# Cross-attention with four score banks, one key projection per batch, and another order of the weighted sum

### Which function is being tuned?

```python
x = x + xattn(layernorm(x), ctx_1024, wq, wk, wv, wo, rel_bias)   # 128 batches, T = 32, S = 257, D = 256
x = x + pooled_attention(layernorm(x), ...)
x = x + ffn_8_experts_top2(layernorm(x), ...)

def xattn(q, ctx, wq, wk, wv, wo, rel_bias):
    q, k, v = heads(q @ wq), heads(ctx @ wk), heads(ctx @ wv)
    weights = softmax(einsum('bhtd,bhsd->bhts', q, k) + bias, axis=-1)
    return merge(einsum('bhts,bhsd->bhtd', weights, v)) @ wo
```

### What does the change do?

All four score groups have banks of their own, and the scores of a batch are issued as two alternating pairs. To free the banks, the keys have one bank (two halves of 256 columns), the values one, and the weighted sum shares the bank of the first transposes, so turn n waits until keep_attn has read the sum of n-1 (s_added). Key 256 is projected once for all batches in the stage before, and GpSimd copies its column into each batch's keys within masked_q. TensorE's order becomes: scores n, weigh n-1, keys n+1, values n+1, turn n. On ScalarE the high part of the context of n+2 moves from the head of the step to behind the high part of the keys of n+1; on VectorE keep_attn of n-1 comes behind the low part of the keys of n+1. GpSimd's order stays masked_q n, low_ctx n+2, weigh_last n-1.

```diff
 # GpSimd, masked_q(n, k)
+                pool.tensor_copy(kT_parts[:, :, k % 2, :, S - 1], m["klast"][:, :, :, bass.ds(n, 1)].squeeze(3)).then_inc(s_klast, 1)
                 pool.wait_ge(s_qf, 2 * CH * (n + 1))
                 alone(pool, m)
                 pool.tensor_tensor(qbd[1][:, k % 2], qf[:], qbd[0][:, k % 2].bitcast(F32), ALU.subtract).then_inc(s_qbd, 1)
 # TensorE, scores
-                for side_by_side in (groups[0:2], groups[2:]):
+                pe.wait_ge(s_qbd, n + 1)
+                pe.wait_ge(s_klast, n + 1)
+                pe.wait_ge(s_kk, n + 1)
+                after(pe, s_biased, GROUPS * n)
+                for pair in range(GROUPS // 2):
                     for i, (a, b) in enumerate(EXACT):
-                        for g in side_by_side:
+                        for g in (2 * pair, 2 * pair + 1):
 # TensorE, turn
                 for c in range(SC):
                     after(pe, s_ptk[c], n)
+                    if c == 0:
+                        after(pe, s_added, n)
 # TensorE, weigh
-                after(pe, s_added, n)
 # TensorE, step
-                    scores(j, k, range(GROUPS - 1))
-                    if more:
-                        keys(j, k + 1, 0)
+                    scores(j, k)
                     if not (isinstance(j, int) and j == 0 and k == 0):
                         weigh(j - 1 if k == 0 else j, (k - 1) % RING)
-                    scores(j, k, range(GROUPS - 1, GROUPS))
                     if more:
-                        keys(j, k + 1, 1)
+                        keys(j, k + 1)
                         values(j, k + 1)
                     turn(j, k)
 # ScalarE, step
-                    if not (last and k >= RING - 2):
-                        high_ctx(j, k + 2)
                     after(act, s_ptmm[1], n - 1)
                     after(act, s_last, n - 1)
                     after(act, s_rinv, n - 1)
-                    exps(n, k, range(GROUPS - 1))
+                    exps(n, k, range(GROUPS))
                     if more:
-                        high_k(n + 1, k + 1, 0)
-                        high_k(n + 1, k + 1, 1)
-                    exps(n, k, range(GROUPS - 1, GROUPS))
+                        high_k(n + 1, k + 1)
+                    if not (last and k >= RING - 2):
+                        high_ctx(j, k + 2)
                     if more:
                         keep_v(n + 1, k + 1)
 # VectorE, step
-                    biased(n, k, range(GROUPS - 1))
+                    biased(n, k, range(GROUPS))
                     if more:
-                        low_k(n + 1, k + 1, 0)
+                        low_k(n + 1, k + 1)
                     if not (isinstance(j, int) and j == 0 and k == 0):
                         keep_attn(n - 1, k - 1)
-                    biased(n, k, range(GROUPS - 1, GROUPS))
-                    if more:
-                        low_k(n + 1, k + 1, 1)
```

More of the change, by code:

```diff
@@ L38 @@
 SP2 = S + S % 2
+SK = SC * P
 GT = 4
@@ L92, in load_context @@
 def load_context(eng, d, m, n, k):
-    eng.dma_start(m["ctxT"][:, k, :, 0:S],
-                  d["ctxT"].rearrange("(c p) b s -> p c b s", p=P)[:, :, bass.ds(n, 1), :]).then_inc(m["s_ctx"][k], 16)
+    eng.dma_start(m["ctxT"][:, k, :, :],
+                  d["ctxT"].rearrange("(c p) b s -> p c b s", p=P)[:, :, bass.ds(n, 1), 0:SK]).then_inc(m["s_ctx"][k], 16)
 def load_expert(eng, d, m, e):
@@ L141, in project_queries @@
         pvl = ctx.enter_context(nc.psum_tensor("pvl", [B, 512], F32))
+        pkl = ctx.enter_context(nc.psum_tensor("pkl", [P, 512], F32))
         s_x = [sem("x_loaded_first"), sem("x_loaded_second"), sem("x_loaded_rest")]
@@ L147, in project_queries @@
         s_stats, s_mv, s_ve, s_rstd, s_xn = sem("q_stats"), sem("q_mv"), sem("q_ve"), sem("q_rstd"), sem("q_xn")
-        s_wh, s_w, s_pad = sem("wq_high"), sem("wq_split"), sem("padding_zeroed")
+        s_wh, s_w = sem("wq_high"), sem("wq_split")
+        s_klmm, s_klh, s_klk = sem("klast_mm"), sem("klast_high"), sem("klast_split")
         s_xTmm, s_xTh, s_xTk, s_qmm, s_qk = (sem(n) for n in ("q_xT_mm", "q_xT_high", "q_xT_split", "q_mm", "q_kept"))
@@ L164, in _ @@
             sp.dma_start(m["x"][:, 2 * GT:TILES, :], x[:, 2 * GT:TILES, :]).then_inc(s_x[2], 16)
-            sp.wait_ge(s_pad, 1)
             for k in range(RING):
@@ L238, in group @@
                     normed(c + 1)
-            dve.memset(m["ctxT"][:, :, :, S:SP2], 0.0).then_inc(s_pad, 1)
             statistics(0)
@@ L248, in _ @@
             dve.tensor_copy(vlast[:], pvl[:, 0:D].rearrange("b (g h e) -> b h g e", g=GROUPS, h=HPG)).then_inc(s_vlk, 1)
+            dve.wait_ge(s_klh, 1)
+            dve.tensor_tensor(m["klast"][:, 1], pkl[:, 0:CH * B].rearrange("p (c b) -> p c b", c=CH),
+                              m["klast"][:, 0].bitcast(F32), ALU.subtract).then_inc(s_klk, 1)
             peeled(dve, NGRP, group)
@@ L254, in _ @@
             act.copy(wqs[0][:], wq[:]).then_inc(s_wh, 1)
+            act.wait_ge(s_klmm, 1)
+            act.copy(m["klast"][:, 0], pkl[:, 0:CH * B].rearrange("p (c b) -> p c b", c=CH)).then_inc(s_klh, 1)
             def group(c):
@@ L274, in _ @@
             mm.then_inc(s_vl, 1)
+            for half in range(CH):
+                for c in range(CH):
+                    mm = pe.matmul(pkl[:, B * half:B * (half + 1)], m["wk"][:, c, P * half:P * (half + 1)],
+                                   ctxlast[:, c, :], start=(c == 0), stop=(c == CH - 1))
+            mm.then_inc(s_klmm, 1)
             ident = m["const"][:, C_IDENT:C_IDENT + P]
@@ L310, in cross_attention @@
         raw = m["ctxT"]
-        ctxT = split("ctxT", [P, 2, CH, SP2])
+        ctxT = split("ctxT", [P, 2, CH, SK])
         zeros = sb("zero_rows", [P, D])
@@ L314, in cross_attention @@
         qbd = split("qbd", [P, 2, CH, HPG, T])
-        kT = split("kT", [P, 2, CH, SP2])
+        kT_parts = sb("kT", [P, 2, 2, CH, SP2], F32R)
+        kT = [kT_parts[:, part] for part in range(2)]
         v = m["w3"][:, 0:2 * SC * D].rearrange("p (u c d) -> p u c d", u=2, c=SC)
-        sc = sb("sc", [P, 2, GROUPS, S])
+        sc = m["spare"][:, 0:2 * GROUPS * S].rearrange("p (u g s) -> p u g s", u=2, g=GROUPS)
         nmax = sb("nmax", [P, 2, GROUPS])
@@ L326, in bank @@
             return ctx.enter_context(nc.psum_tensor(name, [P, 512], F32))
-        pkv = [bank("pkv0"), bank("pkv1")]
-        psc = [bank("psc0"), bank("psc1"), bank("psc2")]
+        pk, pv = bank("pk"), bank("pv")
+        psc = [bank(f"psc{g}") for g in range(GROUPS)]
         ppt = [bank("ppt0"), bank("ppt1")]
-        ppv = bank("ppv")
+        ppv = ppt[0]
         s_ctx = m["s_ctx"]
@@ L336, in cross_attention @@
         s_qf, s_qbd = sem("masked_q"), sem("qbd_ready")
-        s_kh = [sem("k0_high"), sem("k1_high")]
-        s_kmm = [sem("k0_mm"), sem("k1_mm")]
-        s_kk = [sem("k0_kept"), sem("k1_kept")]
+        s_kpad, s_klast = sem("key_padding_zeroed"), sem("last_key_placed")
+        s_kmm, s_kh, s_kk = sem("k_mm"), sem("k_high"), sem("k_kept")
         s_vmm, s_vk = sem("v_mm"), sem("v_kept")
@@ L419, in _, with keys @@
             ident = m["const"][:, C_IDENT:C_IDENT + P]
-            def keys(j, k, half):
+            def keys(j, k):
                 n = RING * j + k
[L424 to L430, removed]
+                pe.wait_ge(s_cl, n + 1)
+                after(pe, s_kk, n)
+                for half in range(CH):
+                    for ch in range(CH):
+                        mm = exact3(pe, pk[:, SK * half:SK * (half + 1)], [w[:, ch, P * half:P * (half + 1)] for w in wk],
+                                    [c[:, k % 2, ch, :] for c in ctxT], ch == 0, ch == CH - 1)
+                mm.then_inc(s_kmm, 1)
@@ L432, in values @@
             def values(j, k):
                 n = RING * j + k
-                pe.wait_ge(s_kk[0], n + 1)
+                after(pe, s_vk, n)
                 for c in range(SC):
                     for ch in range(CH):
-                        mm = exact3(pe, pkv[k % 2][:, D * c:D * (c + 1)], [x[:, k % 2, ch, P * c:P * (c + 1)] for x in ctxT],
+                        mm = exact3(pe, pv[:, D * c:D * (c + 1)], [x[:, k % 2, ch, P * c:P * (c + 1)] for x in ctxT],
                                     [w[:, ch, :] for w in wv], ch == 0, ch == CH - 1)
@@ L439, in values, with scores @@
                 mm.then_inc(s_vmm, 1)
-            def scores(j, k, groups):
+            def scores(j, k):
                 n = RING * j + k
[L445 to L451, removed]
-                for side_by_side in (groups[0:2], groups[2:]):
+                pe.wait_ge(s_qbd, n + 1)
[3 more added lines that the diff above has]
+                for pair in range(GROUPS // 2):
@@ L453, in scores @@
                     for i, (a, b) in enumerate(EXACT):
-                        for g in side_by_side:
+                        for g in (2 * pair, 2 * pair + 1):
                             r = GD * (g % 2)
```

(29 more changed lines are left out.)

### What did one profiled run look like?

The page is one execution under the profiler, slowest core; times in us unless marked ns, Lnnn a source line. Parts: engine busy times, 40 slices in busy tenths (PEclk is TensorE's granted clock), DMA queues, the critical chain, the costliest instruction groups (busy, mean ns, idle before and its releaser), DMA issues. The chain is left out here.

```text
span 2079.6 us, 46343 instructions
## 1 busy us (share of the span) xinstructions
PE 1892.4 (91%) x12828; PEld 1661.9 (80%) x12829; DVE 1104.2 (53%) x3355; ACT 909.7 (44%) x2260; POOL 838.1 (40%) x1151
## 2 busy tenths in 40 slices
PE   6799999999999999999878995299999999999980
PEld 4799999999999999999645653288888888888870
DVE  6465556665566555666347887533333333333334
ACT  2466655566666665556344443222222222222220
POOL 1355555555555555555223555344043043031406
PEclk9999999999999999999778986599999999999995
DMA  6311111111111111111100011322020220201205
GB/s 188 83 48 47 41 47 51 47 47 41 47 47 47 41 47 47 51 45 49 61 1 13 28 40 49 119 94 88 28 88 28 88 88 28 88 26 49 86 26 157
DMA packets 91393, 121.33 MB, mean 58 GB/s; under 512 B 8944, under 2 KB 80800, under 8 KB 91232
## 3 DMA queue, kind: packets, MB, share of 16 engines
q1 hardware_dynamic: 78112, 78.45, 12.9%
q0 software_dynamic: 12672, 41.95, 5.9%
q10 hardware_dynamic: 576, 0.52, 0.1%
HBM read 88.24 MB, written 32.66 MB: 58 GB/s over the span
## 5 line engine op out<-in xcount | busy, mean ns | idle before, releaser
L375 POOL TENSOR_TENSOR ctxT_lo<-ctxT_all,ctxT_hi 128x516 fp32r<-128x516 f32 x128 | 166.3, 1299 | 445.5 <-ACT ctxT_hi L519 445.5
L535 ACT ACTIVATE pr<-sc,nmax 128x257 f32<-128x257 f32 x512 | 256.9, 503 | 85.2 <-DVE nmax L600 79.7
L483 PE MATMUL ppv<-rows 128*128 128x64 f32 x2048 | 244.2, 273 | 0.8 <-ACT rows L557 0.8
L483 PEld LDWEIGHTS ppv<-rows 128*128 128x128 f32 x2048 | 241.2, 193 | 1.2 <-ACT rows L557 1.0
L88 PE MATMUL p<-w_hi,xT_hi 128*128 x568 | 235.3, 414 | 1.3 <-DVE xT_lo L1458 1.3
L88 PE MATMUL p<-w_hi,xT_lo 128*128 x568 | 224.2, 395 | 0.0
L88 PE MATMUL p<-w_lo,xT_hi 128*128 x568 | 223.1, 393 | 0.0
L600 DVE CUSTOM_DVE_ANT_0 sc<-psc,negbias_all 128x257 f32<-128x257 f32 x512 | 204.4, 425 | 23.7 <-PE psc L456 2.5
L1474 DVE TENSOR_TENSOR h<-g,p 128x512 f32<-128x512 f32 x142 | 97.7, 688 | 213.5 <-PE p L88 213.5
L525 ACT CAST kT_hi<-pkv 128x258 fp32r<-128x258 f32 x256 | 92.9, 363 | 248.5 <-PE pkv L88 248.5
L575 DVE TENSOR_TENSOR kT_lo<-pkv,kT_hi 128x258 fp32r<-128x258 f32 x256 | 109.0, 426 | 153.1 <-ACT kT_hi L525 152.6
(11 more groups left out here) (200 smaller groups left out, 4814.9 us busy)
## 6 DMA issues: line engine op xcount, KB each, us to landing
ctxT_all<-in_ctxT SPq DMA_DIRECT2D x128, 257.0 KB, 2.8
rows<-in_w POOLq DMA_DIRECT2D x24, 1024.0 KB, 8.0
ys_scratch<-zero_rows SPq DMA_DIRECT2D x32, 288.0 KB, 3.2
xt<-xs_scratch SPq DMA_DIRECT2D x71, 128.0 KB, 2.0
ys_scratch<-ysb SPq DMA_DIRECT2D x71, 128.0 KB, 1.7
attn_all<-vlast_scratch SPq DMA_DIRECT2D x4, 1024.0 KB, 14.3
out_x<-x_all SPq DMA_DIRECT2D x8, 512.0 KB, 3.1
x_all<-in_x SPq DMA_DIRECT2D x1, 3072.0 KB, 14.7
```

Source lines behind the costliest of these rows:

```text
L375: pool.tensor_tensor(ctxT[1][:, k % 2], raw[:, k % RING], ctxT[0][:, k % 2].bitcast(F32), ALU.subtract).then_inc(s_cl, 1)
L483: mm = pe.matmul(ppv[:, GD * g:GD * (g + 1)], prT[:, c, g, :], v[:, k % 2, c, GD * g:GD * (g + 1)], start=(c == 0), stop=(c == SC - 1))
L535: act.activation(pr[:, k % 2, g, :], sc[:, k % 2, g, :], ACT.Exp, bias=nmax[:, k % 2, g:g + 1], scale=-1.0, accum_out=rsum[:, k % 2, g:g + ...
```

### How long did it take before?

| | |
|---|---|
| median of 3 runs | 2085.97 us (2085.1 to 2086.38) |
| span of the profiled execution | 2079.6 us |
| TensorE busy, 200 to 1000 us | 800.0 of 800 us, granted clock 1.00 |
| one batch, from the lone score group (start 502.02) to the next one (509.36) | 7.34 us |
| VectorE, ScalarE, GpSimd busy, 400 to 600 us | 120.35, 120.27, 101.07 of 200 us |
| weigh, 16 matmuls, from its start to the next work of TensorE | 1.82 us |
| turn, 8 transposes, the same | 0.97 us |
| ScalarE: high part of the context (128x516), of a key half (128x258), copy of 128x512 from PSUM | 0.64, 0.35 to 0.38, 0.59 us |
| VectorE: low part of a key half, copy of 128x512, four adds of keep_attn | 0.43, 0.69, 0.92 us |
| GpSimd waits for the high part of the context | 417.6 us in 122 waits, 100 to 1000 us |

### What was predicted before the run?

It took TensorE as the pace before, and after the change a loop through ScalarE and GpSimd of 9.94 us a batch. The loop's 330 us gave 2416 us, the low clock's 64 us made 2480 us, range 2385 to 2620.

### Did it help?

Change in run time: +29.8%.

The changed kernel takes 2705.56 us (2703.13 to 2707.43) against 2085.97 us before: 1.298 times as long, 95% interval 1.296 to 1.300. It loses 620 us, all in the attention stage: from the first to the last batch the mean distance of two batches was 7.32 us and is 12.20 us, and 127 x 4.88 us is 620 us.

What follows compares the result with a forecast made beforehand.

Steps and rivals of the forecast that it cites:

- the direction: Whole kernel: slower, at 0.96, against same at 0.01 and faster at 0.03.
- Who paces the stage: Attention stage before the change: TensorE busy throughout 200 to 1000 us, 7.34 us a batch, other engines idle 40% or more.
- What the change saves: TensorE's scores: two pairs fit in the 0.92 us of three groups, so its own work falls to about 6.7 us a batch.
- The loop: Attention stage, keys through ScalarE and GpSimd to the next scores: 9.94 us a batch, 2.6 us lost, times 127 is 330 us.
- The stall ahead of the turn: TensorE in the attention stage: idles about 2.7 us before each turn.
- The clock: TensorE in the attention stage: stalls lower the granted clock, about half the batches lose some 1 us, 64 us more.
- The 1 us: Attention stage: loss assumed for each batch hit by the low clock; 1.4 us in all batches would give about 2600 us.
- the term: Low-clock addition for the attention stage, forecast at 64 us.
- the sum: Whole kernel: 2416 us with the longer loop, 2480 us with the low clock added.

### Why the prediction missed the time though it had the direction

**Main cause.** The change put ScalarE's high part of the context of batch n+2 behind the high part of the keys of batch n+1. GpSimd works in a fixed order (low part of the context, last key, masked queries), so the weighted sum of batch n-1, the turn that waits for it, and the scores of the next batch then had to wait for those keys. With this one move undone the kernel takes 2148.22 us instead of 2705.56. Of the 620 us that the whole change costs, about 300 are the longer loop itself and about 319 the low clock that its stall brings about.

**Who paces the stage: right.** Before, TensorE was busy in all of the 600 us from 200 to 800 and a batch took 7.32 us. In the changed kernel it became the waiting engine, idle in 23% of them.

**What the change saves: right.** I said that four paired score groups fit in the 0.92 us of three, so that TensorE's own work falls from 7.3 to 6.7 us. With the context and the adds of the weighted sum (keep_attn) in their old places a batch took 6.65 us and the kernel 1998.32 us, 0.959 times the kernel before (0.957 to 0.961). The Trainium skill, page "TensorE: Matmul & The Clock Gate", section "Part 3: Packing small matmuls — row/col tiling", says that matmuls which need only a part of the array's rows can run in it at the same time. The trace agrees: the four groups, twelve matmuls on half the rows, took 0.91 us, where twelve starts 0.12 us apart would take 1.44.

**The loop: right, and close in size.** The loop is: keys, high and low part of the context, last key, masked queries, scores, weighted sum, and keys again. I added it up to 9.94 us a batch. At full clock it was 9.72 us, and 9.75 us where extra matmuls filled the stall. (9.72 - 7.32) x 127 is 305 us, where I had 330. Two things hold back the next scores, the masked queries and the turn ahead of them, and the order of these two came out the other way: I had the queries ready 5.65 us behind the keys and the turn done at 5.2, and measured were 5.35 and 5.48. The stall ahead of the turn, which I had put at 2.7 us, was 2.8 us.

**The clock: the step that failed.** I saw that the clock might fall in the stall, and took it as half the batches losing 1 us, 64 us in all. It cost about 319 us: with 22 useless matmuls a batch in the stall, all waits unchanged, the kernel took 2386.32 us instead of 2705.56, at a granted clock of 1.00 instead of 0.75. Both factors were too small, the loss above all. Three batches of five ran low, and each lost 4.3 us. The 1 us rested on no row. The fall of the clock that I had gone by, in the query stage of the kernel before, is a short one, 3.4 us from 23.8 to 27.2 us (granted clock third from the end):

```profile
23.00:24.00 1.00, 0.28 (x1) 0.28 (x2) 1.00 (x4) 0.00 (x0) 0.52 (x1) 0.89 0.00 0
...
27.00:28.00 1.00, 1.00 (x6) 0.81 (x5) 0.09 (x1) 0.35 (x1) 0.83 (x1) 0.91 0.12 32
```

In the attention stage of the changed kernel 74 of 77 spells lasted 10.2 us. The work of TensorE on the loop (turn, scores, weighted sum and keys) is 5.3 us at full clock; in a low batch nearly all of it ran at 0.50 and took 9.5 us, 1.8 times as long. With that loss, 4.2 us a batch, in half of 127 batches, the term is 267 us and the sum about 2680. The mechanism was on the table; the size was guessed, not worked out from the TensorE work in the loop.

The Trainium skill, page "TensorE: Matmul & The Clock Gate", section "HAM oscillation — how this bites in real kernels", describes a loop whose wait in each tile lets the next tile start at the low clock, every time. The trace agrees in kind, but here only three rounds of five ran low. The stalls differ too: those that the Trainium skill describes are waits for DMA, some 3 to 5 us long, and these are waits for VectorE of 2.8 us.

**The rest of the change.** VectorE's adds of the weighted sum (keep_attn) now stand behind its low part of the keys, which is a second, smaller fault. They hold the transposes of the turn, since the bank of these now carries the weighted sum. With the context in its old place this still cost 150 us (2148.22 us against 1998.32 with the adds in their old place too), with the clock at 1.00.

### What carries over to other kernels?

An instruction that is moved on an engine with idle time moves everything behind it on the engines that wait for it, in their fixed orders: follow each from its new releaser around to the busiest engine, and see whether a batch ahead has become a batch behind. Where the busiest engine, here TensorE, stalls in each round of a loop, price two cases: the loop at full clock, and the loop with all its TensorE work at the low clock, which took 1.8 times as long here. Here the two were 9.7 and 14 us a batch, and three rounds of five took the second. Where the loop can't be made shorter at once, work that fills the stall can pay: here 22 useless matmuls a batch gave back 319 us, though the kernel stayed 300 us slower than the one before. A bank that is shared to make room ties its next user to the last reader's place in that engine's order; put that reader first.

### What did the runs show of the hardware?

A fall of the granted clock (1.00 to 0.50, 2.4 to 1.2 GHz) outlasted its cause by far. In the changed kernel it came in a stall of 2.8 us and stayed 10.2 us, in 74 of 77 cases, although TensorE was busy for 9.4 us of it in the spell from 803.6 to 813.8 us. The same stall let the clock fall in three batches of five, in a fixed order. How long it stayed low differed: 3.4 us in the query stage of the kernel before, behind a stall of 2.1 us, and 6.8 us in 81 of 87 cases where GpSimd weighed the last key ahead of the low part of the context.

At the clock of 0.50 the work of TensorE took less than twice the time: 9.5 us against 5.3 for turn, scores, weighted sum and keys, and 0.21 us against 0.12 from one projection matmul of 256 columns to the next.

A stall of 1.0 us in each batch of 7.84 us left the clock at 1.00 from 200 to 800 us, while stalls of 0.99 and 1.55 us in one batch, with 1.1 us of transposes between, brought it down in most batches. What the chip weighs in that case these runs do not settle.
